# Reordering the last two attention rows ahead of FFN 2 in a fused macaron block

## The chip, the cores and the metric

One core of a Trainium2 chip runs the whole kernel as one program. The metric is device time in microseconds (us) of one execution. A core has five engines with queues of their own, each in order: TensorE (PE in the profile, its weight loads PEld), VectorE (DVE), ScalarE (ACT), GpSimd (POOL) and SyncE (SP), which here issues the DMAs. They meet only at semaphores.

## What is computed

A macaron block over 4096 tokens (16 batches of 256) of width 128, all in float32:

```python
x = x + 0.5 * ffn(layernorm(x))
x = x + attention(layernorm(x))
x = x + 0.5 * ffn(layernorm(x))
```

`ffn` is a mixture of 16 experts of width 64 with a shared expert of width 128. A gate gives `sigmoid(x @ gate_kernel) + bias`; the two best of four groups stay, the four best experts in them are kept, and their scores, normalised and times 2.5, weight `silu(x Wg) * (x Wu) @ Wd`. `attention` has 16 heads of width 8 with random features: `q' = exp(q rf / 8 - |q|)`, `k'` alike, `kv = sum k' v`, `out = q' kv / (q' sum k' + 1e-6)`, and then an output projection with a bias.

## The kernel before

Everything stays in on-chip memory (`X`). Each FFN runs over 8 chunks of 512 tokens, attention over 16 rows (one batch of 256 tokens each, numbered 0 to 15). Each engine has its program written out by hand. Rows 2 to 11 are a loop, the others are unrolled. In `row(a, p)` every engine does its part of several rows at once: the k features, the kv products and the q features of row a; the product of q' and kv (`o_product`), the transposition (`transpose_o`), division (`divide`), its transposition (`transpose_on`), projection and addition of row a - 1; the stacks and norms of row a + 1; the transposed LayerNorm output and QKV product of row a + 2. `has(a, k)` says whether row a + k exists, `last(a)` that a is 15; `last(a + 1)` is row 14.

In rows 14 and 15 the work of rows to come falls away, and the entry to FFN 2 takes its place. FFN 2's chunk 0 is f = 8 (`CHUNKS`), its chunk 1 is f = 9. Chunk 0 needs these in order:

- LayerNorm: `ln_stats` on VectorE (L855), `rstd_of` and `ln_apply` on GpSimd (`xn`, L488), the transposition on TensorE, then the copies `xt_sb` (L1222) and `x_hi` (L1237) on VectorE and `x_lo` on GpSimd. `xn` and `stats` have one buffer each, so that the statistics of chunk 1 wait for the `xn` of chunk 0.
- routing: `logits` on TensorE (L1290, it reads `xt_sb`), `scores_exp` on ScalarE (L621), `sigmoid` on VectorE (L1098 and L1100), `scores_to_tokens` on TensorE (L1296), `route_scores` and the steps of `route` on VectorE (L897 to L981, `kept` is L960, `combine` L981), `transpose_combine` on TensorE (L1302), `weights_copy` on ScalarE (`cwt`). SyncE then writes `cwt` to DRAM and reads it back, spread over the partitions, into `cw`. The first expert block's `gated` (L1013) needs `cw`.

Before FFN 2's loop proper, chunk 0 also holds what is left of row 15: behind the first gate product come `o_product(15)` and `logits(9)`; then the second gate product, `transpose_o(15)`, `transpose_combine(8)`, and so on. The product `o_product(a)` (L1552) waits for `kv_own`, the masked kv matrix that `kv_mask(a)` (L1183) makes on VectorE from the output of `transpose_kv(a)` (L1538), which itself needs `kv_copy(a)` of ScalarE. The division is L1162, L1163, L1168; `transpose_on` L1573; `projection` L1579; the addition of the projection `add_projection` L1176, behind which GpSimd adds the `bias` (L551). `stack_copy` is L1153.

Order in row 14 on VectorE: norms of row 15, `ln_stats` of chunk 1, `divide(13)`, `stack_copy(15, 3)`, `xt_sb`, `stack_copy(15, 1)`, `add_projection(13)`, `kv_mask(14)`, `x_hi`. Order in row 15 on TensorE: k units 2 and 3, `logits(8)`, `o_product(14)`, the kv products, q unit 0, `scores_to_tokens(8)`, q unit 1, `transpose_o(14)`, q unit 2, the LayerNorm transposes of chunk 1, q unit 3, `transpose_on(14)`, `transpose_kv(15)`, `projection(14)`.

Of the kernel before, what the change touches and what calls it, by code (L numbers as in the profile page):

```python
# [53 lines left out]
ROWS = TOKENS // BT  # L54
# [32 lines left out]
def macaron_kernel(nc, x, wall, gate_k, gate_b, wqkv, wout, b_out, rft, pair_sel, norm_sel, out):  # L87
# [3 lines left out]
    with ExitStack() as ctx:  # L91
# [196 lines left out]
        def has(a, k):  # L288

            return not isinstance(a, int) or 0 <= a + k < ROWS  # L290

        def last(a):
            return isinstance(a, int) and a == ROWS - 1
# [286 lines left out]
        def _(act):  # L580
# [36 lines left out]
            def scores_exp(f, bank):  # L617

                act.wait_ge(logits_ready, f + 1)
                act.wait_ge(scores_tok_ready, f)  # L620
                nc.scalar.activation(scores_t[:], bank[:, 0:P], ACT.Exp, scale=-1.0).then_inc(scores_exp_ready, 1)  # L621
# [136 lines left out]
            def q_features(a, u):  # L758
                act.wait_ge(feat_ready, 8 * a + (4 + u + 1))

                if not isinstance(a, int) or a > 0:
                    act.wait_ge(o_ready, a)
                nc.scalar.activation(exp_q[:, u * CT:(u + 1) * CT], pG[:, u % 2], ACT.Exp,  # L763
                                     scale=NF ** -0.5).then_inc(exp_done, 1)
# [13 lines left out]
            def kv_copy(a):  # L778
                act.wait_ge(kv_ready, 2 * a + (2 + KV_CREDIT))
                if not isinstance(a, int) or a > 0:  # L780
                    act.wait_ge(kv_tr_ready, a)
                copy(kv_t[:], pU[:, 0, 0:BT]).then_inc(kv_copied, 1)

            def row(a, p):
                if has(a, 0):
                    k_features(a, 0)
                    k_features(a, 1)
                if has(a, 1):
                    qk_hi(a + 1, 0)
                    qk_hi(a + 1, 1)  # L790
                if has(a, 0):
                    k_features(a, 2)
                if last(a):
                    scores_exp(CHUNKS, T0[:])
                if has(a, 0):
                    k_features(a, 3)
                if first_row(a):
                    y_copy(CHUNKS - 1)
                if has(a, 1):
                    norm_logs(a + 1)  # L800
                if has(a, 1):
                    norms(a + 1)
                if has(a, -1):
                    o_copy(a - 1)
                if has(a, 0):
                    kv_copy(a)
                    q_features(a, 0)
                    q_features(a, 1)
                if has(a, 1):
                    stack_copy(a + 1, 2)  # L810
                if has(a, 0):
                    q_features(a, 2)
                if has(a, 2):
                    x_t_copy(a + 2)
                if has(a, 0):
                    q_features(a, 3)
                if has(a, -1):
                    on_copy(a - 1)
                if has(a, 1):
                    stack_copy(a + 1, 0)  # L820
# [28 lines left out]
        def _(dve):  # L849
# [336 lines left out]
            def row(a, p):  # L1186

                if has(a, 1):
                    qk_lo(a + 1, 0)
                    squared_norms(a + 1)  # L1190
                    qk_lo(a + 1, 1)
                    v_copy(a + 1, 0, 1 - p)
                    v_copy(a + 1, 1, 1 - p)
                    norm_parts(a + 1)
                if has(a, 2) and not first_row(a):
                    ln_apply(a + (2 + LN_ATT), (a + 2) * BT, 2)
                elif last(a + 1):

                    dve.wait_ge(att_x_done, 4)
                    ln_stats(LN_FFN2 + 1, CT, TILES)  # L1200
                if last(a):
                    sigmoid(CHUNKS)
                if has(a, -1):
                    divide(a - 1)
                if last(a):
                    route_scores(CHUNKS, T0[:])
                    route(CHUNKS, 0, 4)
                if has(a, 1):
                    stack_copy(a + 1, 3)
                if first_row(a):  # L1210
                    add_y(CHUNKS - 1, CHUNKS - 1, pC)
                if has(a, 3):
                    att_stats(a + 3)
                elif a == ROWS - 3:

                    dve.wait_ge(att_x_done, 2)
                    ln_stats(LN_FFN2, 0, TILES)
                if last(a + 1):
                    dve.wait_ge(xt_ready, LN_FFN2 + 1 + XT_CREDIT)
                    dve.wait_ge(logits_ready, CHUNKS)  # L1220
                    dve.wait_ge(xlo_ready, CHUNKS)
                    nc.vector.tensor_copy(xt_sb[:], T2[:])  # L1222
                if last(a):
                    route(CHUNKS, 4, 8)
                if has(a, 2):
                    x_tl_part(a + 2)
                if has(a, 1):
                    stack_copy(a + 1, 1)
                if first_row(a):

                    dve.wait_ge(ffn_x_done, CHUNKS)
                if has(a, -1):
                    add_projection(a - 1)
                if has(a, 0):
                    kv_mask(a)
                if last(a + 1):
                    nc.vector.tensor_copy(x_hi[:, 0:CT], T2[:]).then_inc(xhi_ready, 1)  # L1237
                if last(a):
                    route(CHUNKS, 8, ROUTE_STEPS + 1)
# [26 lines left out]
        def _(pe):  # L1266
# [27 lines left out]
            def scores_to_tokens(f, bank=T1[:]):  # L1294
                pe.wait_ge(scores_ready, f + 1)
                nc.tensor.transpose(bank[:, 0:P], scores_t[:], ident[:]).then_inc(scores_tok_ready, 1)  # L1296
# [286 lines left out]
            def row(a, p):  # L1583
                if has(a, 0):

                    pe.wait_ge(qk_odd_ready, 2 * a + 1)
                    k_unit(a, 2)
                    k_unit(a, 3)
                if last(a):
                    pe.wait_ge(qk_even_ready, 2 * ROWS)  # L1590
                    logits(CHUNKS, T0[:])
                if first_row(a):
                    last_down(BLOCKS - 1)

                    pe.wait_ge(gated_done, CHUNKS * BLOCKS + Q_CREDIT)
                if has(a, -1):
                    o_product(a - 1)
                if has(a, 0):

                    kv_product(a, 0, p)  # L1600
                    kv_product(a, 1, p)

                    pe.wait_ge(qk_even_ready, 2 * a + 2)
                    q_unit(a, 0)
                if last(a):
                    scores_to_tokens(CHUNKS, T0[:])
                if has(a, 0):
                    q_unit(a, 1)
                if has(a, -1):
                    transpose_o(a - 1)  # L1610
                if has(a, 1):
                    k_stack_parts(a + 1)
                    transpose_stack(a + 1, 2)
                    transpose_stack(a + 1, 3)
                if has(a, 0):

                    pe.wait_ge(qk_odd_ready, 2 * a + 2)
                    q_unit(a, 2)
                if first_row(a):
                    transpose_y(CHUNKS - 1, pC)  # L1620
                if has(a, 2):
                    if has(a, 1):
                        pe.wait_ge(xtl_ready, a + 2)
                    transpose_x(a + (2 + LN_ATT), T2, 2)
                if last(a + 1):
                    pe.wait_ge(xtl_ready, ROWS)
                    transpose_x(LN_FFN2, T2, TILES)
                if last(a):
                    pe.wait_ge(qk_odd_ready, 2 * ROWS)
                    transpose_x(LN_FFN2 + 1, T1, TILES)  # L1630
                if has(a, 0):
                    q_unit(a, 3)
                if has(a, 1):

                    pe.wait_ge(qk_even_ready, 2 * a + 3)
                    transpose_stack(a + 1, 0)
                if has(a, -1):
                    transpose_on(a - 1)
                if has(a, 1):
                    k_unit(a + 1, 0)  # L1640

                    pe.wait_ge(qk_odd_ready, 2 * a + 3)
                    transpose_stack(a + 1, 1)
                if has(a, 0):
                    transpose_kv(a)
                if has(a, 1):
                    k_unit(a + 1, 1)
                if has(a, -1):
                    projection(a - 1)
                if has(a, 2):  # L1650
                    qkv_product(a + 2)
# [64 lines left out]
```

## Time and profile before

| | us |
|---|---|
| median of 3 runs | 503.49 (503.46 to 506.15) |
| profiled execution | 505.59 |
| its span | 503.8 |
| granted clock, mean over the span | 0.993 |
| TensorE, VectorE, ScalarE, GpSimd busy | 93%, 80%, 76%, 57% |

The span is the stretch that the profiler sees from the first to the last instruction; the rest of the execution's time lies around it. Attention's row 14 runs at about 308 to 319 us of the span, row 15 from there to 327, and FFN 2 from there to the end. The granted clock is a share of TensorE's full speed: 1.00 is 2.4 GHz and 0.50 is 1.2 GHz. Matmuls overlap, so that the next one starts before the one ahead of it has ended.

### The profile page before, as it was taken

The page shows a single profiled execution, that of the slowest core. Times are in us where ns is not written, and L with a number is a line of the kernel's source. Part 1 is how long each engine was busy: PE and PEld are TensorE (multiplying, and loading weights), DVE is VectorE, ACT ScalarE, POOL GpSimd, SP SyncE. Part 2 cuts the span into 40 slices and gives each one's busy share as a digit, 9 for nine tenths or more (in the row PEclk, how much of TensorE's full clock was granted, in tenths as well). Part 3 has the DMA queues.
Part 4 walks back from the last instruction along what each step waited for, and adds up shares of the span by engine and source line. Part 5 has one row for each costly group of instructions (what it writes and reads, how often), then busy time and mean ns, then how long its engine had stood idle before and what let it go on. Part 6 is the DMA issues. An engine that isn't in the chain of part 4 may idle for free.

```text
span 503.8 us, 11604 instructions
## 1 busy us (share of the span) xinstructions
PE 469.7 (93%) x3120; PEld 374.9 (74%) x3120; DVE 401.1 (80%) x1209; ACT 382.5 (76%) x771; POOL 285.1 (57%) x319
## 2 busy tenths in 40 slices
PE   0699999999999999999999999779999999999995
PEld 0467787787877777888888887656877878778783
DVE  4587888988878777788888886678889888897763
ACT  4367877878685488999999998648778787796552
POOL 3567676766785773323232234536767667676554
PEclk9989999999999999999999999899999999999999
DMA  6084672561724430000000000024725627447251
GB/s 207 24 189 133 130 169 48 121 133 40 167 72 98 101 71 1 2 2 0 0 0 0 0 3 1 1 70 101 171 68 122 157 57 167 105 106 168 72 124 42
DMA packets 25600, 40.83 MB, mean 81 GB/s; under 512 B 3288, under 2 KB 8800, under 8 KB 25568
## 3 DMA queue, kind: packets, MB, share of 16 engines
q1 hardware_dynamic: 25136, 38.69, 33.1%
q10 hardware_dynamic: 432, 1.77, 0.9%
q8 instruction: 13, 0.21, 0.2%
q14 instruction: 19, 0.16, 0.1%
HBM read 37.83 MB, written 2.62 MB: 80 GB/s over the span
## 4 chain that ended last, share of the span: by engine, by line
PE 72%; DVE 9%; issue 7%; ACT 4%; POOL 4%; DMA 3%; POOLq 0%; SPq 0%; DVEq 0%; ACTq 0%
PE pG L1275 6%; PE pG L1276 5%; PE pG L1277 5%; PE pY L1275 5%; PE pY L1277 5%; PE pY L1276 5%; PE T L1491 4%; PE pU L1275 3%; PE pU L1277 3%; PE pU L1276 3%; PE pG L1516 3%; PE pU L1552 3%; PE pG L1507 3%; PE pU L1530 3%; PE pC L1275 2%
## 5 line engine op out<-in xcount | busy, mean ns | idle before, releaser
L496 POOL TENSOR_TENSOR gated_lo<-gated,gated_hi 128x512 fp32r<-128x512 f32 x144 | 186.1, 1296 | 80.7 <-ACT gated_hi L588 80.4
L588 ACT ACTIVATE gated_hi<-gated 128x512 fp32r<-128x512 f32 x144 | 91.0, 632 | 67.0 <-DVE gated L1013 65.8
L683 ACT ACTIVATE silu_g<-pG 128x512 f32<-128x512 f32 x128 | 75.7, 591 | 2.3 <-PE pG L1277 2.0
L1007 DVE TENSOR_TENSOR pU<-pU,silu_g 128x512 f32<-128x512 f32 x80 | 55.9, 699 | 20.4 <-PE pU L1277 16.3
L1275 PE MATMUL pG<-x_hi,w_hi 128*128 (+1 forms) x144 | 65.3, 453 | 4.9 <-ACT silu_s L677 2.6
L1013 DVE TENSOR_TENSOR gated<-pU,cw 128x512 f32<-128x512 f32 x80 | 55.3, 692 | 9.4 <-issue 3.5
L1275 PE MATMUL pY<-gated_hi,w_hi 128*128 128x512 f32 x144 | 56.8, 395 | 2.0 <-POOL gated_lo L496 2.0
L1276 PE MATMUL pG<-x_lo,w_hi 128*128 (+1 forms) x144 | 57.4, 398 | 0.0
L1277 PE MATMUL pG<-x_hi,w_lo 128*128 (+1 forms) x144 | 57.3, 398 | 0.0
L1277 PE MATMUL pY<-gated_hi,w_lo 128*128 128x512 f32 x144 | 56.4, 392 | 0.0
L1276 PE MATMUL pY<-gated_lo,w_hi 128*128 128x512 f32 x144 | 56.2, 390 | 0.0
L551 POOL TENSOR_TENSOR X<-X,bout_rows 128x256 f32 (+1 forms) x16 | 11.8, 737 | 77.3 <-DVE X L1176 77.3
L1275 PEld LDWEIGHTS pG<-x_hi,w_hi 128*128 128x128 f32 x144 | 27.6, 192 | 17.5 <-issue 6.8
L763 ACT ACTIVATE silu_g<-pG 128x512 f32<-128x512 f32 x64 | 36.6, 599 | 2.5 <-PE pG L1516 1.6
L1275 PE MATMUL pU<-x_hi,w_hi 128*128 (+1 forms) x96 | 38.3, 399 | 0.0
L1276 PE MATMUL pU<-x_lo,w_hi 128*128 (+1 forms) x96 | 38.0, 395 | 0.0
L1277 PE MATMUL pU<-x_hi,w_lo 128*128 (+1 forms) x96 | 37.9, 395 | 0.0
L756 ACT ACTIVATE exp_k<-pG 128x512 f32<-128x512 f32 x64 | 35.9, 631 | 1.0 <-PE pG L1507 1.0
L1007 DVE TENSOR_TENSOR pC<-pC,silu_g 128x512 f32<-128x512 f32 x48 | 33.4, 697 | 3.2 <-PE pC L1277 3.0
L1013 DVE TENSOR_TENSOR gated<-pC,cw 128x512 f32<-128x512 f32 x48 | 33.2, 692 | 1.6
L1275 PEld LDWEIGHTS pY<-gated_hi,w_hi 128*128 128x128 f32 x144 | 27.0, 188 | 9.7 <-POOL gated_lo L496 2.3
L1277 PEld LDWEIGHTS pG<-x_hi,w_lo 128*128 128x128 f32 x144 | 27.6, 192 | 6.2
(154 smaller groups left out, 1139.3 us busy)
## 6 DMA issues: line engine op xcount, KB each, us to landing
cw<-combine_rows SPq DMA_DIRECT2D x128, 256.0 KB, 5.6
X<-x_dram SPq DMA_DIRECT2D x8, 256.0 KB, 2.7
out_dram<-X SPq DMA_DIRECT2D x8, 256.0 KB, 2.1
exp_k<-wall_dram ACTq DMA_DIRECT2D x1, 576.0 KB, 4.8
silu_g<-wall_dram ACTq DMA_DIRECT2D x1, 576.0 KB, 6.1
gated<-wall_dram ACTq DMA_DIRECT2D x1, 576.0 KB, 7.6
combine_rows<-cwt SPq DMA_DIRECT2D x16, 32.0 KB, 1.8
wqkv_sb<-wqkv_dram SPq DMA_DIRECT2D x1, 192.0 KB, 6.7
```

What stands on the lines that cost most here:

```text
L496: nc.gpsimd.tensor_tensor(gated_lo[:, j % 3], gated[:, j % 3], gated_hi[:, j % 3].bitcast(F32), ALU.subtract).then_inc(gated_lo_done, 1)
L588: return nc.scalar.activation(o, i, ACT.Copy)
L683: nc.scalar.activation(silu_g[:, (j - 1) % 4], pG[:, j % 2], ACT.Silu).then_inc(silu_done, 1)
L756: nc.scalar.activation(exp_k[:, cols], pG[:, u % 2], ACT.Exp, scale=NF ** -0.5).then_inc(exp_done, 1)
L763: nc.scalar.activation(exp_q[:, u * CT:(u + 1) * CT], pG[:, u % 2], ACT.Exp, scale=NF ** -0.5).then_inc(exp_done, 1)
L1007: tt(up, up, silu_g[:, (j - 1) % 4], ALU.mult).then_inc(s_used, 1)
L1013: tt(gated[:, j % 3], up, factor, ALU.mult).then_inc(gated_done, 1)
L1275: nc.tensor.matmul(o, w_h, x_h, start=start, stop=False)
L1276: nc.tensor.matmul(o, w_h, x_l, start=False, stop=False)
L1277: return nc.tensor.matmul(o, w_l, x_h, start=False, stop=stop)
L1491: last = nc.tensor.matmul(bank[0:STACK, i * BT + t * P:i * BT + (t + 1) * P], stack[:, 2 * QG * t + 2 * s + i, :], ident_r[:], start=True, ...
L1507: last = nc.tensor.matmul(pG[:, u % 2, i * BT:(i + 1) * BT], qk_r[:, QG + 2 * half + i, t * P:(t + 1) * P], rf_r[:], start=True, stop=True)
```

## The change

On VectorE `divide(13)` stands ahead of the statistics of chunk 1 in row 14. In row 15 the logits of chunk 0 stand behind the kv products on TensorE, and ScalarE's exponential of them behind `kv_copy`. The transposition of the kv matrix follows `scores_to_tokens(8)` directly, which itself comes behind q unit 1 and `transpose_o(14)`, and VectorE masks it ahead of the routing steps. Row 14's `kv_mask` and rows 0 to 14 of `transpose_kv` stay where they were: `has(a, 1)` in place of `has(a, 0)` excludes row 15 alone. The number of instructions and of DMAs is the same.

```diff
--- before.py
+++ after.py
@@ -790,9 +790,6 @@
                     qk_hi(a + 1, 1)
                 if has(a, 0):
                     k_features(a, 2)
-                if last(a):
-                    scores_exp(CHUNKS, T0[:])
-                if has(a, 0):
                     k_features(a, 3)
                 if first_row(a):
                     y_copy(CHUNKS - 1)
@@ -804,6 +801,9 @@
                     o_copy(a - 1)
                 if has(a, 0):
                     kv_copy(a)
+                if last(a):
+                    scores_exp(CHUNKS, T0[:])
+                if has(a, 0):
                     q_features(a, 0)
                     q_features(a, 1)
                 if has(a, 1):
@@ -1194,15 +1194,16 @@
                     norm_parts(a + 1)
                 if has(a, 2) and not first_row(a):
                     ln_apply(a + (2 + LN_ATT), (a + 2) * BT, 2)
-                elif last(a + 1):
-
-                    dve.wait_ge(att_x_done, 4)
-                    ln_stats(LN_FFN2 + 1, CT, TILES)
                 if last(a):
                     sigmoid(CHUNKS)
                 if has(a, -1):
                     divide(a - 1)
+                if last(a + 1):
+
+                    dve.wait_ge(att_x_done, 4)
+                    ln_stats(LN_FFN2 + 1, CT, TILES)
                 if last(a):
+                    kv_mask(a)
                     route_scores(CHUNKS, T0[:])
                     route(CHUNKS, 0, 4)
                 if has(a, 1):
@@ -1231,7 +1232,7 @@
                     dve.wait_ge(ffn_x_done, CHUNKS)
                 if has(a, -1):
                     add_projection(a - 1)
-                if has(a, 0):
+                if has(a, 1):
                     kv_mask(a)
                 if last(a + 1):
                     nc.vector.tensor_copy(x_hi[:, 0:CT], T2[:]).then_inc(xhi_ready, 1)
@@ -1586,9 +1587,6 @@
                     pe.wait_ge(qk_odd_ready, 2 * a + 1)
                     k_unit(a, 2)
                     k_unit(a, 3)
-                if last(a):
-                    pe.wait_ge(qk_even_ready, 2 * ROWS)
-                    logits(CHUNKS, T0[:])
                 if first_row(a):
                     last_down(BLOCKS - 1)
 
@@ -1601,13 +1599,16 @@
                     kv_product(a, 1, p)
 
                     pe.wait_ge(qk_even_ready, 2 * a + 2)
+                if last(a):
+                    logits(CHUNKS, T0[:])
+                if has(a, 0):
                     q_unit(a, 0)
-                if last(a):
-                    scores_to_tokens(CHUNKS, T0[:])
-                if has(a, 0):
                     q_unit(a, 1)
                 if has(a, -1):
                     transpose_o(a - 1)
+                if last(a):
+                    scores_to_tokens(CHUNKS, T0[:])
+                    transpose_kv(a)
                 if has(a, 1):
                     k_stack_parts(a + 1)
                     transpose_stack(a + 1, 2)
@@ -1641,7 +1642,7 @@
 
                     pe.wait_ge(qk_odd_ready, 2 * a + 3)
                     transpose_stack(a + 1, 1)
-                if has(a, 0):
+                if has(a, 1):
                     transpose_kv(a)
                 if has(a, 1):
                     k_unit(a + 1, 1)
```

## Rows read from the trace of the kernel before

**Rows 1.** The page, part 1: busy time and share of the span, TensorE.

```profile
PE 469.7 (93%) x3120; PEld 374.9 (74%) x3120; DVE 401.1 (80%) x1209; ACT 382.5 (76%) x771; POOL 285.1 (57%) x319
```

**Rows 2.** Windows: start:end, length, busy us (instructions) by engine, then granted clock, DMA.

```profile
25.90:29.40 3.50, 3.50 (x11) 2.68 (x10) 2.44 (x15) 1.12 (x2) 1.54 (x4) 0.51 0.82 202
312.80:316.30 3.50, 1.22 (x10) 1.02 (x9) 2.14 (x13) 1.21 (x3) 1.69 (x4) 0.98 0.02 5
316.30:319.50 3.20, 3.12 (x16) 3.12 (x17) 1.92 (x4) 1.83 (x4) 0.61 (x1) 0.50 0.01 3
...
326.20:329.70 3.50, 2.04 (x18) 1.24 (x20) 3.14 (x16) 1.51 (x4) 0.61 (x1) 1.00 0.00 0
```

**Rows 3.** Timeline, row 14 of attention: start, duration, engine, line; idle before in brackets.

```profile
310.68 3.15 POOL L488 TENSOR_SCALAR xn<-X,meanvar,rstd 128x128 f32<-128x128 f32 x4
...
311.24 0.60 PE L1566 MATMUL pC<-ident,o_sb 128*128 128x128 f32 x4
...
313.93 0.87 DVE L861 BATCH_NORM_STATS2 stats<-X 128x6 f32<-128x128 f32 x4 [2.73 <-POOL xn L488]
...
315.26 0.16 DVE L1162 TENSOR_SCALAR den<-pC 128x32 f32<-128x32 f32 x1
...
316.25 0.68 DVE L1153 CAST qk_r<-T 104x512 fp32r<-104x512 f32 x1
...
316.38 0.69 PE L1573 MATMUL pC<-ident,on 128*128 128x128 f32 x2 [1.22 <-DVE on L1168]
...
318.80 0.97 PE L1579 MATMUL pC<-wout_sb,on_t 128*128 128x128 f32 x4
```

**Rows 4.** Timeline, the same TensorE stretch one row earlier (row 13), first and last.

```profile
305.17 0.41 PE L1573 MATMUL pC<-ident,on 128*128 128x128 f32 x2
...
306.47 0.61 PE L1579 MATMUL pC<-wout_sb,on_t 128*128 128x128 f32 x4
```

**Rows 5.** Timeline, row 15 of attention, up to FFN 2's first gate product.

```profile
319.80 0.42 DVE L1176 TENSOR_TENSOR X<-pC,X 128x256 f32<-128x256 f32 x1 [0.95 <-PE pC L1579]
...
320.47 0.68 DVE L1237 CAST x_hi<-pY 128x512 fp32r<-128x512 f32 x1
...
321.30 0.43 PE L1290 MATMUL T<-xt_sb,gk 128*32 128x128 f32 x8 [1.07 <-DVE x_hi L1237]
...
321.52 1.07 PE L1552 MATMUL pU<-silu_g,kv_own 128*32 128x256 f32 x16
...
322.36 0.95 DVE L1100 RECIPROCAL scores_t<-scores_t 128x128 f32<-128x128 f32 x1
...
323.39 0.50 PE L1516 MATMUL pG<-qk_r,rf_r 104*128 104x512 f32 x1
...
324.07 0.60 PE L1566 MATMUL pC<-ident,o_sb 128*128 128x128 f32 x4
...
327.25 0.48 PE L1275 MATMUL pG<-x_hi,w_hi 128*128 128x512 f32 x1
```

**Rows 6.** Timeline, first chunk of FFN 2.

```profile
329.40 1.07 PE L1552 MATMUL pU<-silu_g,kv_own 128*32 128x256 f32 x16 [1.20 <-DVE kv_own L1183]
...
331.20 0.27 DVE L981 SCALAR_TENSOR_TENSOR combine<-kept,w_sum 128x64 f32<-128x64 f32 x1
...
332.55 0.27 PE L1302 MATMUL T<-ident,combine 128*128 128x128 f32 x1
...
333.11 0.26 ACT L588 ACTIVATE cwt<-T 64x128 f32<-64x128 f32 x1
...
340.16 0.69 DVE L1013 TENSOR_TENSOR gated<-pU,cw 128x512 f32<-128x512 f32 x1 [1.81 <-issue]
```

**Rows 7.** L920 by itself (min/median/max ns), and the timeline of one case in FFN 2.

```profile
L920 DVE TENSOR_TENSOR g_wins<-g_sum x16: 215/224/1374, 15.4 to 461.6; 128x64 f32<-128x64 f32 x16
...
358.46 2.55 POOL L496 TENSOR_TENSOR gated_lo<-gated,gated_hi 128x512 fp32r<-128x512 f32 x2
...
359.78 1.31 DVE L920 TENSOR_TENSOR g_wins<-g_sum 128x64 f32<-128x64 f32 x1
```

## The prediction

> **What bounds the kernel now.** I read the page first. Over the whole span TensorE is busy 93% of the time [rows 1], so a microsecond that TensorE idles at the seam between attention and FFN 2 is paid in full, unless something else is already late there. The change touches only rows 14 and 15 of attention and the first chunk of FFN 2, so next I read the windows of busy time around it, then the timeline of row 14, of row 13 as its undisturbed pattern, of row 15, and of the entry.
>
> Four things stop TensorE there. (1) In row 14 `transpose_on(13)` starts at 316.38 after 1.22 us of idleness, released by VectorE's `on` [rows 3]. The division that makes `on` had its input long before: `transpose_o(13)` ran from 311.24 for 0.60. But on VectorE it stood behind `ln_stats`, which waited 2.73 for GpSimd's `xn` (310.68 to 313.83). (2) Right after, the granted clock is 0.50 from 316.3 to 319.5, the 1.2 GHz level. In the 3.5 us before, TensorE had been busy for 1.22 only. Elsewhere near the seam a stretch with 2.04 of 3.5 busy kept the full clock [rows 2]. (3) In row 15 everything stands behind the copy of `x_hi` at 320.47: the logits (321.30, after 1.07 idle) and behind them `o_product(14)` at 321.52 [rows 5]. (4) In FFN 2 `o_product(15)` waits 1.20 for `kv_own`, which VectorE makes behind eight steps of routing [rows 6]. Everything later follows in order from there, up to the first expert block's `gated` at 340.16, which waits 1.81 for the routing weights' way through DRAM; that way begins with `cwt` at 333.11 [rows 6]. So the worth of the change is how much earlier `cwt` comes, if VectorE keeps up.
>
> **A: division ahead of statistics (row 14).** No instruction is added or removed. The division starts when `transpose_o(13)` ends, 311.84, and from its first instruction to the start of `transpose_on` it takes 316.38 - 315.26 = 1.12 [rows 3], so it is over at about 312.96, inside the 2.73 us in which VectorE waits for `xn` anyway. Its cost is nothing while that wait stays over 1.12. The statistics still start at 313.93. Behind them `stack_copy(15, 3)` takes the place of the division: 315.26 in place of 316.25, 0.99 earlier. `transpose_on(13)` starts where TensorE's idle time of 1.22 began, at 316.38 - 1.22 = 315.16, and TensorE next waits for that stack copy, which ends at 315.26 + 0.68 = 315.94, a wait of about 0.35. At full clock the chain stack transposes, kv transposes, k unit, projection shifts by that 0.99. I take **1.0**. Bounds: 0, if the stack copy slips back; 1.2, the whole idle time. Queued behind on SP: nothing. On GpSimd `bias(13)` and with it `ln_apply(17)`, `x_lo_part(8)` follow VectorE's addition and so come earlier too.
>
> **The clock.** From the start of `transpose_on` to the projection's last end, row 13 takes 307.08 - 305.17 = 1.91 [rows 4], row 14 takes 319.77 - 316.38 = 3.39 [rows 3]; 0.1 of the difference is a wait for the stack copy, so the low clock costs **1.4** there. After the change the two idle times become the one for `xn`, which stays, and 0.35. In the 3.5 us that held 1.22 of work there are then the 1.22, 0.5 of transposes and k unit (the pattern of [rows 4]) and 0.3 of stack transposes: 2.0 busy, as in the stretch that kept its clock [rows 2]. So where this fall happens now, it should be gone.
>
> **B: row 15, logits behind the kv products.** Before, `o_product(14)` starts 321.52 - 319.80 = 1.72 after the addition of the projection. After, it needs only `kv_mask(14)`, which ends about where `x_hi` starts, 0.67 after the addition, and a hand-over: 0.8. Gain **0.9**. Bound from below 0.2, the logits' slot alone (321.30 to 321.52).
>
> **C: from `o_product(14)` to FFN 2's first gate product, a loss.** Before it takes 327.25 - 321.52 = 5.73 [rows 5]. After: the logits now stand inside it, +0.22. ScalarE's exp, VectorE's addition and reciprocal follow them; from the logits' end (321.73) to the reciprocal's (323.31) this takes 1.58. Before, `o_product` and the kv products covered it. Now only two q units and `transpose_o(14)` do: those took from 323.39 to 324.67, 1.28, and since the logits' last 0.21 overlaps what is next (their 0.43 against the 0.22 to `o_product`), 1.05 is left as cover. So `scores_to_tokens(8)`, which stands ahead of `transpose_kv(15)`, the q units 2 and 3 and the LayerNorm transposes, stops TensorE for 0.55. The kv transposes, 0.35 (two such take 0.41 with their overlap in [rows 4]), formerly lay in the waits for `on` and for ScalarE's copy; they are now ahead of q unit 2 on the path. Hand-overs 0.1. Together **-1.2**. On ScalarE the q features are queued behind the exponential, whose input comes 0.2 ahead of theirs, so they lose nothing more; on VectorE the division of row 14 is queued behind the sigmoid. Bounds: -0.6 (the stall is hidden) to -1.8 (no cover at all for the 1.58).
>
> **D: `kv_mask(15)` ahead of routing.** Its transposes follow the scores', VectorE masks right behind the division, and `o_product(15)` follows the gate product without its idle 1.20 [rows 6]. Gain **1.2**.
>
> **What VectorE pays.** The division of row 14 now starts behind a reciprocal that ends 1.87 + 0.43 + 1.58 = 3.9 after the start of `o_product(14)` (the logits stand 1.87 behind it, at the place of 323.39), where `transpose_o` let it start at 3.15. So the routing weights `combine`, ready at 331.47 now, gain only about 1.0 of the 1.9 of TensorE. The transposition of `combine` sits at 332.55 [rows 6], so 1.08 of slack goes down to about 0.1, and 0.25 more behind it, since `cwt` waits for ScalarE's `silu_s` as well. Another engine can eat this. `g_wins` at 359.78 takes 1.31, until GpSimd's two `gated_lo` from 358.46 on have ended, against a median of 0.22 [rows 7]. GpSimd's `x_lo_part(9)` will run when `kept` is due: up to 0.9 later. I take about 0.4 of it as covered by the slack, price the rest at nothing in the sum, and keep 0.5 to 0.9 for the range.
>
> The page "SBUF — State Buffer" of the Trainium skill, section "Who interferes with whom", says that a VectorE instruction with two SBUF inputs and a GpSimd one that reads SBUF shut each other out, and that issue order decides who waits. The trace agrees for `g_wins` at 359.78 [rows 7]. By that rule `divide`, whose data lie in PSUM, runs under GpSimd's `xn` without charge; were it shut out for one `xn` of 0.8 it would still end inside the wait of 2.73, so A is 1.0 by either, and `kept` is the instruction in danger.
>
> **Sum.** At full clock 1.0 + 0.9 - 1.2 + 1.2 = **1.9 us**; where the clock falls before and not after, 1.9 + 1.4 = **3.3 us**. The profiled execution took 505.59 (span 503.8, 1.8 around it): it should become 505.59 - 3.3 = 502.3. The median of the three unprofiled runs is 503.49, 2.1 lower, and two of them lie 0.03 apart, a third at 506.15. The profile has two falls of the clock, here and at 25.9 to 29.4 [rows 2]; without the first alone it would be 504.2. I read the median as an execution without the fall in row 14, so it gains 1.9: 503.49 - 1.9 = 501.6, rounded to **501.5**.
>
> **Rivals.**
> 1. The fall is in the median run too and goes away: 503.49 - 3.3 = 500.2. For it: the fall followed a pattern of waits that every run has. Against it: runs 2 us apart. Chance 0.25.
> 2. VectorE becomes the bound: `kept` meets `x_lo_part(9)` and the transposition of `combine` waits 0.5 to 0.9. Then `cwt` gains 1.0 to 1.4: 502.3. For it: slack of 0.1, the stretched instruction of [rows 7]. Against it: part of it lies under `silu_s`. Chance 0.2.
> 3. No effect: `gated` at 340.16 waits for weights whose way through DRAM (333.11 to 340.16) grows by what `cwt` gains. 503.5. Against it: SyncE has nothing else to issue there. Chance 0.05.
> 4. Slower: `scores_to_tokens(8)` waits longer than I think. All of row 15's rest stands behind it in TensorE's order, so each microsecond counts in full. It turns the sign from a stall of 0.55 + 1.9 = 2.5 us on; at 4 us (if the exponential's turn on ScalarE, now behind `kv_copy`, slips behind q features) 505.0. The chain is 1.58 long, so this needs an added wait that no row shows. Chance 0.05.
> My forecast has 0.45.
>
> **Range.** From 500.2, less 0.4 for a C of -0.8, to 502.3 plus the rest of rival 2: **499.8 to 502.9**. About 1% (5.0 us) is what a measurement of this kernel can tell from no change. No case reaches 498.4 except both clock and every bound at its best, and 508.5 needs rival 4 doubled: faster 0.04, same 0.94, slower 0.02.
>
> **What would show it.** A: `den` of row 13 at about 311.9 and `transpose_on` without 1.2 idle; granted clock 1.00 in the windows after it. B: `o_product(14)` about 0.8 after the addition. C: a wait of about 0.55 ahead of the scores' transposition, none before. D: no idle time before `o_product(15)`. VectorE: `kept` or the weights' transposition waiting. `cwt` 3.3 earlier in the profile and `gated` as much. I am wrong if `gated` does not follow `cwt`, or if a new stretch at 1.2 GHz follows the waits of row 15.

## The result and the profile after

| | before | after |
|---|---|---|
| median of 13 runs, us | 504.54 (503.08 to 508.62) | 501.92 (500.79 to 502.80) |
| profiled execution, us | 505.59 | 502.54 |
| its span, us | 503.8 | 500.7 |
| granted clock, mean over the span | 0.993 | 0.996 |

The ratio is 0.9927, with a 95% interval of 0.9905 to 0.9949: 0.73% or 3.7 us faster (2.6 to 4.8). The medians lie only 2.6 apart, since the runs of before spread upwards; the means of the 13 runs, 505.21 and 501.86, lie 3.36 apart. The forecast was 501.5 within 499.8 to 502.9. The time lies in the range, but by each of the three measures the gain is more than the 1.9 us that the forecast took for an unprofiled run. The profiled execution became 3.05 us shorter, of the 3.3 that the sum for the profile had.

The page after, parts 1 and 4:

```profile
PE 468.1 (93%) x3120; PEld 373.0 (74%) x3120; DVE 400.9 (80%) x1209; ACT 381.9 (76%) x771; POOL 285.0 (57%) x319
...
PE 72%; DVE 9%; issue 7%; ACT 5%; POOL 4%; DMA 2%; POOLq 0%; DVEq 0%; SPq 0%; ACTq 0%
```

The shares are within a point of those of before: a change at one seam doesn't show here. It shows in the windows around row 14. Start:end, length, busy us (instructions) of PE, PEld, DVE, ACT and POOL, granted clock, share of the DMA engines, GB/s:

```profile
313.20:316.70 3.50, 2.05 (x17) 1.75 (x17) 2.41 (x12) 2.06 (x6) 1.69 (x4) 1.00 0.02 5
316.70:319.90 3.20, 3.09 (x43) 2.34 (x46) 2.27 (x5) 2.25 (x6) 2.10 (x3) 1.00 0.02 5
```

[rows 2] has 1.22 us of TensorE's work in the first stretch and a granted clock of 0.50 in the second. Here there are 2.05 us of work, and the clock stays at 1.00, the 2.4 GHz level.

The timeline of row 14 after (the traces start some tenths apart: GpSimd's `xn` began at 310.68 and begins at 311.12 now, so 0.44 is to be taken off when a position is compared):

```profile
311.12 3.13 POOL L488 TENSOR_SCALAR xn<-X,meanvar,rstd 128x128 f32<-128x128 f32 x4
...
311.68 0.60 PE L1567 MATMUL pC<-ident,o_sb 128*128 128x128 f32 x4
...
312.32 0.19 DVE L1162 TENSOR_SCALAR den<-pC 128x32 f32<-128x32 f32 x1 [0.68 <-PE pC L1567]
...
314.35 0.87 DVE L861 BATCH_NORM_STATS2 stats<-X 128x6 f32<-128x128 f32 x4 [0.93 <-POOL xn L488]
...
315.43 0.40 PE L1574 MATMUL pC<-ident,on 128*128 128x128 f32 x2
...
315.68 0.66 DVE L1153 CAST qk_r<-T 104x512 fp32r<-104x512 f32 x1
...
316.39 0.58 PE L1492 MATMUL T<-ident_r,stack 128*104 128x128 f32 x4 [0.32 <-DVE qk_r L1153]
...
317.29 0.61 PE L1580 MATMUL pC<-wout_sb,on_t 128*128 128x128 f32 x4
```

The division runs from 312.32 under `xn`; the wait of `stats` is 0.93 in place of 2.73; `transpose_on` (315.43) has no wait any more; and the one that took its place, for `stack_copy(15, 3)`, is 0.32 long. Row 15 and the entry to FFN 2:

```profile
317.93 0.42 DVE L1176 TENSOR_TENSOR X<-pC,X 128x256 f32<-128x256 f32 x1 [0.23 <-PE pC L1580]
...
318.74 1.07 PE L1553 MATMUL pU<-silu_g,kv_own 128*32 128x256 f32 x16
...
320.50 0.40 PE L1291 MATMUL T<-xt_sb,gk 128*32 128x128 f32 x8
...
321.61 0.95 DVE L1100 RECIPROCAL scores_t<-scores_t 128x128 f32<-128x128 f32 x1
...
322.62 0.33 PE L1297 MATMUL T<-ident,scores_t 128*128 128x128 f32 x1 [0.62 <-DVE scores_t L1100]
...
325.51 0.48 PE L1276 MATMUL pG<-x_hi,w_hi 128*128 128x512 f32 x1
...
326.39 1.07 PE L1553 MATMUL pU<-silu_g,kv_own 128*32 128x256 f32 x16
...
326.96 0.16 DVE L968 TENSOR_SCALAR w_sum<-w_sum 128x4 f32<-128x4 f32 x1
...
327.81 1.29 POOL L480 TENSOR_TENSOR x_lo<-xt_sb,x_hi 128x512 fp32r<-128x512 f32 x1
...
328.21 0.97 DVE L960 TENSOR_TENSOR kept<-masked,others 128x64 f32<-128x64 f32 x1
...
329.21 0.28 DVE L981 SCALAR_TENSOR_TENSOR combine<-kept,w_sum 128x64 f32<-128x64 f32 x1
...
330.09 0.26 ACT L588 ACTIVATE cwt<-T 64x128 f32<-64x128 f32 x1
...
337.03 0.69 DVE L1013 TENSOR_TENSOR gated<-pU,cw 128x512 f32<-128x512 f32 x1 [1.67 <-issue]
```

Three things are to be seen against [rows 5] and [rows 6]. `scores_to_tokens` (322.62) now waits 0.62 for VectorE's reciprocal. `o_product(15)` (326.39) has lost its wait of 1.20. And `kept` takes 0.97, until GpSimd's `x_lo` has ended. Besides, VectorE gets something back: `w_sum + 1e-20` (L968) took 0.59 before, behind the start of GpSimd's bias, and takes 0.16 now, ahead of it. From the trace of before:

```profile
329.09 0.73 POOL L551 TENSOR_TENSOR X<-X,bout_rows 128x256 f32<-128x256 f32 x1 [3.69 <-DVE X L1176]
...
329.26 0.59 DVE L968 TENSOR_SCALAR w_sum<-w_sum 128x4 f32<-128x4 f32 x1
```

To compare kernels I give the steps of the path, each as the time from start to start. xn is GpSimd's `xn` of row 14, add the addition of the projection in row 14, o14 and o15 `o_product`, gate FFN 2's first gate product, gated the first expert block's second product.

| kernel | xn to add | add to o14 | o14 to gate | gate to o15 | o15 to `cwt` | xn to `cwt` | xn to gated |
|---|---|---|---|---|---|---|---|
| before | 9.12 | 1.72 | 5.73 | 2.15 | 3.71 | 22.43 | 29.48 |
| after | 6.81 | 0.81 | 6.77 | 0.88 | 3.70 | 18.97 | 25.91 |
| gain | 2.31 | 0.91 | -1.04 | 1.27 | 0.01 | 3.46 | 3.57 |

### The profile page after: what moved, and what is told of

Its sections match the earlier page's. It is cut to its first block, busy times and chain, and to the rows that moved or that the text cites. A ratio compares the mean times of both kernels' runs of the same rounds, so it can differ in the third digit from the quotient of the medians.

```text
span 500.7 us, 11603 instructions
## 1 busy us (share of the span) xinstructions
PE 468.1 (93%) x3120; PEld 373.0 (74%) x3120; DVE 400.9 (80%) x1209; ACT 381.9 (76%) x771; POOL 285.0 (57%) x319
## 4 chain that ended last, share of the span: by engine, by line
PE 72%; DVE 9%; issue 7%; ACT 5%; POOL 4%; DMA 2%; POOLq 0%; DVEq 0%; SPq 0%; ACTq 0%
PE pG L1276 6%; PE pG L1277 5%; PE pG L1278 5%; PE pY L1276 5%; PE pY L1278 5%; PE pY L1277 5%; PE T L1492 4%; PE pU L1276 3%; PE pU L1278 3%; PE pU L1277 3%; PE pG L1517 3%; PE pU L1553 3%; PE pU L1531 3%; PE pG L1508 2%; DVE pU L1007 2%
```

## The experiments

Ten kernels take the change apart or go beyond it; the eleventh is the changed kernel once more. All keep the computation whole.

### Row 14 alone

```diff
-                elif last(a + 1):
-                    dve.wait_ge(att_x_done, 4)
-                    ln_stats(LN_FFN2 + 1, CT, TILES)
                 if last(a):
                     sigmoid(CHUNKS)
                 if has(a, -1):
                     divide(a - 1)
+                if last(a + 1):
+                    dve.wait_ge(att_x_done, 4)
+                    ln_stats(LN_FFN2 + 1, CT, TILES)
```

> Only the edit of row 14: the division ahead of the statistics; row 15 as before. All is measured from the start of GpSimd's xn of row 14 (310.68 in the profile before), since the traces start some tenths apart. Before, the addition of the projection starts 9.12 behind it and the first expert block's gated 29.48. My theory: order alone gives 1.0 and the clock's fall in row 14, which goes with the shorter idle time, 1.3: addition 6.8 behind xn, gated 27.2, the granted clock 1.00 through row 14; the profiled time 2.3 below a profile before with the fall. Rival, the clock fell by itself and not by these waits: addition at 8.1, gated 28.5, the stretch at 1.2 GHz still there. Rival, the row 15 edits carry the gain: nothing.

Median 503.26 (10 runs), ratio 0.9951 (0.9928 to 0.9974). The addition comes 6.84 behind `xn`, gated 27.03; the clock does not fall in row 14. That is 2.28 at the addition, as expected (6.8 and 27.2). Everything behind it keeps the lengths of before: 1.71, 5.73, 2.15, 3.71.

### Row 15 alone

All of the change's edits but that of row 14.

> Only the edits of row 15 (logits behind the kv products, kv transposes and mask ahead of routing); row 14 as before. My theory, in the steps of the changed kernel's profile: from the addition to o_product(14) 0.8 in place of 1.72, from there to FFN 2's first gate product 6.8 in place of 5.73, from there to o_product(15) 0.9 in place of 2.15: together 1.1 earlier, gated 28.3 behind xn, with the fall of the clock in row 14 still in place where it falls. Rival, VectorE is the bound in the entry (kept is shut out by GpSimd): less than 0.6. Rival, the loss in row 15 (the wait for the scores) eats all: 0.

Median 503.26 (10 runs), ratio 0.9944 (0.9910 to 0.9977). The addition is at 9.08, and then 0.81, 6.77, 0.87: gated 28.29, 1.19 earlier than before. The clock falls in row 14 as in the kernel before:

```profile
312.70:316.20 3.50, 1.20 (x9) 1.02 (x9) 2.20 (x13) 1.19 (x2) 1.68 (x4) 0.96 0.02 5
316.20:319.40 3.20, 3.17 (x17) 3.17 (x17) 1.86 (x3) 1.88 (x4) 0.56 (x1) 0.51 0.01 3
```

The two parts add up: 2.45 (29.48 - 27.03) and 1.19 make 3.64; both together gave 3.57. As both 10-run ratios have intervals of over 2 us, it is the traces that tell the parts apart.

### The wait of row 14 filled with work

```diff
+                if last(a + 1):
+                    k_unit(a + 1, 0, times=4)
                 if has(a, -1):
                     transpose_on(a - 1)
-                if has(a, 1):
+                if has(a, 1) and not last(a + 1):
                     k_unit(a + 1, 0)
+                if has(a, 1):
```

(`times` repeats the two matmuls of the unit.)

> The kernel before, with TensorE kept at work in the wait of row 14: k_unit(15, 0) stands ahead of transpose_on(13) and is issued four times over with the same operands into the same bank, about 1.3 us of matmuls that change nothing in the result. VectorE's order stays. If the idle time is what made the clock fall, the granted clock stays at 1.00 from there on and the addition comes 1.2 earlier (7.9 behind xn), though no wait of the kernel became shorter; gated at 28.2. If the fall is of other origin, the clock is at 0.50 for some 3 us again and the addition comes at 9.1 or, with the repeated matmuls at the low clock, up to 0.5 later.

Median 504.00 (10 runs), ratio 0.9965 (0.9937 to 0.9992). The first stretch of windows is that of [rows 2], the second follows it:

```profile
310.40:313.90 3.50, 2.19 (x17) 1.96 (x17) 2.21 (x13) 1.20 (x2) 1.68 (x4) 1.00 0.02 5
313.90:317.10 3.20, 2.72 (x18) 2.12 (x18) 2.88 (x6) 2.44 (x5) 1.08 (x2) 1.00 0.01 3
```

```profile
312.54 1.16 PE L1507 MATMUL pG<-rf_r,qk_r 104*128 104x256 f32 x8
...
313.92 0.44 PE L1573 MATMUL pC<-ident,on 128*128 128x128 f32 x2 [0.22 <-DVE on L1168]
```

`transpose_on` comes no earlier: 313.92 is 5.69 behind `xn`, and it was 5.70 (316.38 - 310.68). Yet the addition comes 7.83 behind `xn` in place of 9.12, 1.29 earlier, and gated at 28.15, because what follows runs at 2.4 GHz. So a fall of the clock costs 1.3 us here. The edit also moves k unit 0 ahead of `transpose_on`; the next kernel has TensorE's order of row 14 as before, no fall in its profile, and the addition at 7.83 as well. One profile doesn't show that the filling is what kept the clock up.

### The early mask alone

```diff
 # VectorE, row 15
+                    kv_mask(a)
                     route_scores(CHUNKS, T0[:])
 # TensorE, row 15
                     transpose_o(a - 1)
+                if last(a):
+                    transpose_kv(a)
```

(the two old places get `has(a, 1)`, as in the change.)

> The kernel before with only the kv transposes of row 15 behind transpose_o(14) and kv_mask(15) ahead of routing; the logits, and row 14, as before. The scores are ready long before their turn, so there is no new stall. My theory: from o_product(14) to the first gate product 5.73 + 0.35 for the kv transposes, from there to o_product(15) 0.9 in place of 2.15: gated 0.9 earlier (28.6 behind xn). That would mean that nearly the whole net gain of row 15 is this edit, and the logits' move is worth 0.2. Rival, the logits' move is what counts: 0.2 or less here.

Median 504.50 (10 runs), ratio 0.9986 (0.9947 to 1.0026): not to be told from nothing by time. Six of its ten runs had a mean granted clock of 0.984 or 0.985 and five of them took over 505 us, though the profiled one had 0.995. The steps of the trace tell more. The addition is 7.83 behind `xn`, since in this execution the clock did **not** fall, with TensorE's waits as before:

```profile
312.30:315.80 3.50, 1.24 (x10) 1.02 (x9) 2.15 (x13) 1.22 (x3) 1.69 (x4) 1.00 0.02 5
315.80:319.00 3.20, 2.88 (x20) 2.38 (x20) 2.89 (x7) 2.44 (x5) 1.08 (x2) 1.00 0.01 3
```

From the addition on there are 1.72, 5.73 (the 0.35 for the kv transposes that I had expected is 0), 0.88, and then 4.10 to `cwt`, not 3.71: `kept` is shut out by `x_lo`, and the transposition of `combine` waits for it.

```profile
328.35 1.29 POOL L480 TENSOR_TENSOR x_lo<-xt_sb,x_hi 128x512 fp32r<-128x512 f32 x1
...
328.73 0.98 DVE L960 TENSOR_TENSOR kept<-masked,others 128x64 f32<-128x64 f32 x1
...
330.08 0.33 PE L1303 MATMUL T<-ident,combine 128*128 128x128 f32 x1 [0.42 <-DVE combine L981]
```

Addition to gated is 19.57, against 20.36 before: 0.79 gained.

### The logits' move alone

```diff
 # TensorE, row 15
-                if last(a):
-                    pe.wait_ge(qk_even_ready, 2 * ROWS)
-                    logits(CHUNKS, T0[:])
...
                     kv_product(a, 1, p)
+                if last(a):
+                    logits(CHUNKS, T0[:])
...
                     transpose_o(a - 1)
+                if last(a):
+                    scores_to_tokens(CHUNKS, T0[:])
```

(and ScalarE's `scores_exp` behind `kv_copy`.)

> The kernel before with only the logits' move of row 15: logits behind the kv products, the exponential behind kv_copy, scores_to_tokens behind transpose_o(14); kv transposes and mask stay late, row 14 as before. Measured from the start of row 14's xn, in the steps of the profiles so far. Theory A, the two edits of row 15 are independent: the whole row 15 gained 1.19 and the mask alone 0.79 (corrected for the clock), so 0.4 is left for this one: addition to o_product(14) 0.8, from there to the gate product some 6.5 (the wait for the scores is there, 0.6), from there to o_product(15) 1.9, since VectorE starts its division 0.6 later. Theory B, without the early mask the move costs more than it gives, because the routing chain on VectorE becomes later and kv_mask stands behind it: 0 or a loss.

A single run took 502.82. From the addition on: 0.81, 6.57, 1.81, 3.71. Up to `o_product(15)` that is 9.19 against 9.60: 0.41 gained, as theory A has it. The wait in front of `o_product(15)` is still there (0.87):

```profile
326.75 1.07 PE L1553 MATMUL pU<-silu_g,kv_own 128*32 128x256 f32 x16 [0.87 <-DVE kv_own L1184]
```

So row 15 is 0.4 for the logits and 0.8 for the mask. In this execution too the clock did not fall in row 14 (the addition at 7.85).

### `x_lo_part(9)` out of the way of routing

```diff
             row(ROWS - 1, 1)
+            pool.wait_ge(combine_ready, CHUNKS + 1)
             x_lo_part(CHUNKS + 1, 1)
```

> The changed kernel with one wait more on GpSimd: x_lo_part(9) waits for combine, so that kept and combine run with GpSimd idle. If GpSimd's x_lo shuts kept out, kept takes 0.22 in place of 0.97 and combine is ready 0.75 earlier. Whether that is worth anything: by my reading of the profile cwt waits for silu_s on ScalarE (table load, 1.28), and TensorE reaches the transposition of combine at about the same time, so gated behind xn stays at 25.9 (25.8 to 25.9). Rival, VectorE is the bound of the entry: 25.2.

Behind the new wait:

```profile
326.60 0.22 DVE L961 TENSOR_TENSOR kept<-masked,others 128x64 f32<-128x64 f32 x1
...
326.86 0.27 DVE L982 SCALAR_TENSOR_TENSOR combine<-kept,w_sum 128x64 f32<-128x64 f32 x1
...
327.92 0.27 PE L1304 MATMUL T<-ident,combine 128*128 128x128 f32 x1
...
327.98 0.60 ACT L678 ACTIVATE silu_s<-pG 128x512 f32<-128x512 f32 x1
...
328.47 0.26 ACT L589 ACTIVATE cwt<-T 64x128 f32<-64x128 f32 x1
```

A single run took 500.98. `kept` is back at 0.22, and `combine` is ready 0.74 earlier. But `cwt` starts 18.97 behind `xn`, as in the changed kernel, and gated 25.87 against 25.91. The lock is real and cost the changed kernel nothing. By the trace `cwt` stood behind `silu_s` on ScalarE: it starts 0.49 after the start of `silu_s` in both kernels, though here its input, the transposed weights, was ready at 328.19.

### The scores' transposition later

```diff
                 if last(a):
-                    scores_to_tokens(CHUNKS, T0[:])
                     transpose_kv(a)
...
                     q_unit(a, 3)
+                if last(a):
+                    scores_to_tokens(CHUNKS, T0[:])
```

Without the edit on GpSimd:

> The changed kernel with only scores_to_tokens(8) moved behind q unit 3; x_lo_part(9) where it was. The gate product comes 0.54 earlier, as with both edits. kept is shut out by x_lo as in the changed kernel (0.97), so combine stays at 17.8 behind transpose_o(13), while TensorE would reach its transposition at 17.3: cwt 18.2 in place of 18.41, not 17.89. Rival, the slack ahead of silu_s covers it: cwt at 17.9 without the second edit.

And with it:

> The changed kernel with the new wait for the scores taken off TensorE's path: scores_to_tokens(8) stands behind q unit 3, and transpose_kv(15), q unit 2, the LayerNorm transposes of chunk 1 and q unit 3 ahead of it; and x_lo_part(9) behind combine, so that VectorE can follow. Theory: from o_product(14) to the gate product 6.1 in place of 6.77, and cwt and gated 0.5 to 0.6 earlier (gated 25.3 behind xn). Rival, VectorE's chain from the reciprocal over division, mask and thirteen steps of routing is the bound by now, as it does not start earlier: gated at 25.8 though the gate product comes earlier.

From `o_product(14)` to the gate product the two take 6.22 and 6.23 in place of 6.77: 0.54 of the stall's 0.62 is gone. Without the GpSimd edit (one run, 500.88) `kept` takes 0.99, `combine` is late for its transposition and `cwt` gains 0.1 (18.85 behind `xn`):

```profile
326.66 0.99 DVE L960 TENSOR_TENSOR kept<-masked,others 128x64 f32<-128x64 f32 x1
...
328.01 0.33 PE L1303 MATMUL T<-ident,combine 128*128 128x128 f32 x1 [0.42 <-DVE combine L981]
```

With it `cwt` comes at 18.46, 0.51 earlier. There the lock, free until now, was worth 0.4. Gated itself came only 0.07 earlier (25.84), because the weights' way through DRAM took 7.38 from `cwt` on, not 6.94. Over all the profiles here it took 6.9 to 7.4, so one trace can't say how much of the 0.5 is left at gated. The rival (VectorE the bound) falls for `cwt`, which is ahead of that way. Median with both edits 500.60 (5 runs), ratio 0.9919 (0.9880 to 0.9958).

### `xn` on VectorE

```diff
 # GpSimd, row 14
-                    ln_apply(LN_FFN2, 0, TILES)
 # VectorE, row 14
+                if last(a + 1):
+                    ln_apply(LN_FFN2, 0, TILES)
...
                     divide(a - 1)
                 if last(a + 1):
+                    stack_copy(a + 1, 3)
                     dve.wait_ge(att_x_done, 4)
```

> The changed kernel with the wait of row 14 itself taken away: VectorE makes chunk 0's xn (four of 0.34 at the attention rows' size, against GpSimd's 3.13), in the time in which it waited, and stack_copy(15, 3) goes ahead of the statistics. xn of GpSimd is gone, so positions are taken from the end of transpose_o(13). Theory: TensorE's idle 1.13 ahead of the LayerNorm transposes goes away and the addition comes 0.8 to 1.0 earlier; the statistics end no later than before, all behind moves along: 0.9 us faster than the changed kernel, 500.9 to 501.1. Rival, VectorE becomes the bound of row 14 (its copies xt_sb and stack_copy(15, 1) stand behind 1.2 of xn and the statistics): 0 to 0.3.

Median 500.57 (5 runs), ratio 0.9903 (0.9864 to 0.9943).

```profile
309.71 1.11 DVE L873 TENSOR_SCALAR xn<-X,meanvar,rstd 128x128 f32<-128x128 f32 x4
...
309.99 0.60 PE L1568 MATMUL pC<-ident,o_sb 128*128 128x128 f32 x4
...
311.42 0.60 PE L1285 MATMUL pY<-ident,xn 128*128 128x128 f32 x4
...
312.35 0.86 DVE L860 BATCH_NORM_STATS2 stats<-X 128x6 f32<-128x128 f32 x4
...
314.84 0.41 DVE L1175 TENSOR_TENSOR X<-pC,X 128x256 f32<-128x256 f32 x1
```

Four `xn` take VectorE 1.11, against GpSimd's 3.13. The edit has two parts, `xn` and the stack copy, and they were not run apart. TensorE transposes `xn` at 311.42 without a wait, and the addition comes 4.85 behind `transpose_o(13)`, where the changed kernel has 6.25: 1.40 earlier, more than the 0.8 to 1.0 that I expected, since the wait for the stack copy went too. Gated: 24.05 against 25.35. VectorE is not the bound of row 14.

### All three

> The changed kernel with xn on VectorE and stack_copy(15, 3) ahead of the statistics (row 14), with scores_to_tokens(8) behind q unit 3 (row 15), and with x_lo_part(9) behind combine. Measured from transpose_o(13), the two halves gave: addition 4.85 in place of 6.25; gate product 6.23 behind o_product(14) in place of 6.77. Theory, they add up, since they are at different places: addition 4.85, first gate product 11.9, cwt 16.5, gated 23.5 to 23.9 (the weights' way through DRAM has taken 6.9 to 7.4), 1.5 to 1.9 less than the changed kernel, median 500.0 to 500.4. Rival, with row 14 shorter GpSimd's xn of chunk 1 (3.13, behind the addition) becomes late for its transposition ahead of q unit 3, and the half in row 15 is lost: gate product 6.5 or more behind o_product(14).

Its reference, the changed kernel on the same chip:

> The changed kernel itself once more, on the same chip and against the same runs of the kernel before as the version with all three edits. Steps as in its first profile: addition 6.25 behind transpose_o(13), then 0.81, 6.77, 0.88, cwt 3.70 on; granted clock 1.00 through row 14; ratio to before 0.993. If the clock in row 14 falls here too, at the same waits, its absence in the first profile was chance, and the addition is at 7.5 or so.

| from `transpose_o(13)` | add | gate | `cwt` | gated | median us |
|---|---|---|---|---|---|
| changed kernel again | 6.27 | 13.86 | 18.44 | 25.45 | 502.02 (12 runs) |
| all three edits | 4.85 | 11.89 | 16.47 | 23.45 | 500.01 (6 runs) |

```profile
322.86 1.07 PE L1555 MATMUL pU<-silu_g,kv_own 128*32 128x256 f32 x16
...
325.24 0.23 DVE L960 TENSOR_TENSOR kept<-masked,others 128x64 f32<-128x64 f32 x1
...
326.57 0.26 ACT L588 ACTIVATE cwt<-T 64x128 f32<-64x128 f32 x1
...
333.55 0.69 DVE L1013 TENSOR_TENSOR gated<-pU,cw 128x512 f32<-128x512 f32 x1 [1.72 <-issue]
```

The edits add up: 2.0 us at `gated` and 2.0 between the medians. Against the kernel before the ratio is 0.9911 (0.9878 to 0.9943), that of the changed kernel here 0.9946 (0.9920 to 0.9972); those two intervals overlap, but the two kernels ran on the same chip and can be compared with each other: the means, 499.97 of 6 runs and 502.12 of 12, lie 2.15 apart (about 1.1 to 3.2 at 95%). The changed kernel again has no fall in row 14.

## Why the prediction was right, and where it was not

**A, division ahead of statistics: 1.0, right.** Without a fall of the clock the addition comes 7.83 to 7.85 behind `xn` under the old order (the mask alone, the logits alone, the filled wait) and 6.81 to 6.84 under the new: 1.0. The wait for the stack copy is 0.32 where the working had 0.35.

**The clock: size right, 1.3 for 1.4.** With the old order of row 14 the addition comes 9.12 and 9.08 behind `xn` where the clock falls, and 7.83 and 7.85 where it doesn't (the mask alone, the logits alone). Whether the idle time is a cause is less certain. Of the four profiles with the long wait left idle (before, row 15 alone, mask alone, logits alone) two have the fall, of the nine in which it is shortened or filled none has. That speaks for it and doesn't prove it: two falls strewn by chance over 13 profiles would both be among those four in 6 cases of 78. It isn't the whole cause, since the same waits gave a fall in one execution and none in another. What decides is open.

**B 0.9 and D 1.2, right** with 0.91 and 1.27.

**C, -1.2, measured -1.04.** The stall for the scores is 0.62 (0.55 in the working). Mis-sized is the term for the kv transposes: 0.35 by the working, and 0 in the kernel with the early mask alone, where this step keeps its 5.73; they lay in a wait there. In the changed kernel they stand behind the stall and on the path: the step is 6.77 with them and 6.57 in the kernel with the logits' move alone, so they cost 0.2, and 0.22 + 0.62 + 0.2 = 1.04.

**VectorE's slack: right.** `kept` was shut out as foreseen (0.97), and the transposition of `combine` came just in time. Rival 2, VectorE as the bound, falls by the kernel with `x_lo` out of the way: `combine` came 0.74 earlier, `cwt` not at all, and gated by 0.04. It is true one step further on, where TensorE was made faster by 0.54.

**The step that failed** is in the sum: "I read the median as an execution without the fall in row 14, so it gains 1.9". It rested on three runs of the kernel before, two of them near 503.5. With 13 runs its median is 504.54, and the ratio's gain is 3.7 (2.6 to 4.8), which excludes 1.9. It agrees with rival 1, which had 3.3 and a chance of 0.25, and the profiles' 3.57 at gated. The second comparison, with 17 runs of before, gives 2.7 (1.4 to 4.0), between the 2.3 that the order alone is worth at gated (3.57 - 1.29) and the 3.6 with the fall; its interval alone would not exclude 1.9. So the forecast's 501.5 is close to 501.92 partly because two errors offset each other: the base was 1.0 too low (503.49 for 504.54), and between the medians the gain was 0.7 too small (1.9 for 2.6).

How often the fall in row 14 is in an unprofiled execution the runs do not settle, but they say that low clock is common in the kernel before. The mean granted clock is on record for each run of the changed kernel, and for each run of the kernel before in the later comparisons. The profile of the kernel before, with the fall in row 14, has 0.993, and that of the changed kernel 0.996. Of 57 runs of the kernel before 6 had 0.996 or more, and of 25 of the changed kernel 16. Another 21 of the 57 had 0.984 and took 504.5 to 508.6 us; no run of the changed kernel was below 0.987. The medians of before in these comparisons were 505.50 (31 runs), 505.58 (9) and 504.48 (17), so 503.49 was low by each of them. The mean can't say where in the run the clock was low. Two profiles without the fall in row 14 have 0.990, because their low stretch near the start is longer:

```profile
20.00:31.00 11.00, 8.38 (x31) 5.40 (x29) 4.38 (x19) 5.95 (x12) 5.88 (x12) 0.84 0.42 100
20.00:31.00 11.00, 8.67 (x28) 6.28 (x29) 4.80 (x21) 5.89 (x13) 5.98 (x12) 0.53 0.44 102
```

The first line is the kernel before, the second that with row 14 alone. So part of the measured gain may be a low clock elsewhere, in the runs at 0.984, that the change avoids and no profile caught; this is open too.

The rivals of no effect and of a slower kernel fall: the weights' way through DRAM took 6.94 after `cwt` for 7.05 before, and the wait of `scores_to_tokens` is a quarter of the 2.5 that would turn the sign. The forecast gave 0.94 to a change of less than 1%, and the ratio's 0.73% is one.

## What to carry to other kernels

In an in-order queue, put an instruction whose inputs are ready ahead of one that waits. While the wait is the longer of the two (2.73 us against 1.12 here) it costs nothing, and here it was worth 1.0 us directly, and 1.3 more where TensorE's clock had fallen before and did not now. If a chain is moved back to free another (logits), look for what covered its latency before; here two thirds were left, and the rest became a stall that a third order could take off. And three runs don't say which course a kernel usually takes, when its profile shows a fall of the clock worth a quarter of a per cent.

## What was not expected of the hardware

- Behind two idle times of 1.1 to 1.2 us, with 1.2 us of matmuls between them, the granted clock went to 0.50 for some 3.2 us ([rows 2]); behind the same pattern it stayed at 1.00 in the kernel with the early mask alone.
- Between VectorE and GpSimd the one that started second paid. `kept`, behind the start of `x_lo`, took 0.97, and 0.22 when `x_lo` was held back. The Trainium skill, "SBUF — State Buffer", section "Who interferes with whom", has this rule (two SBUF inputs on VectorE against GpSimd's reads, by issue order), and the trace agrees. `w_sum + 1e-20`, which reads one tensor, went the same way in the traces: 0.59 behind the start of GpSimd's bias before, and 0.16 at 326.96 now, just ahead of the bias at 327.12. GpSimd's `xn` did not hold up the division, whose data lie in PSUM: `den` took 0.19 under it.
- On four tiles of 128x128 float32 the subtract-and-multiply of LayerNorm takes GpSimd 3.13 and VectorE 1.11.
